# Last two gated products to GpSimd, the codes turned two steps earlier, the value scaling to ScalarE

## The chip, the cores and the metric

One core of one Trainium2 chip runs the whole program. The metric is the device time of one execution in microseconds (us), shown as the median of several runs. The engines are TensorE (PE; its weight loads are listed apart as PEld), VectorE (DVE), ScalarE (ACT), GpSimd (POOL) and SyncE (SP), which issues the transfers.

## What is computed

The reference normalises x (4 x 1024 tokens of 256), runs an attention whose value path uses only the diagonal of the softmax, runs a product-key layer of 16384 experts, and joins the two:

```python
xn = layernorm(x)
s = xn + mean_over_heads((diag(attn) * (xn @ WV_down)) @ WV_up)
q = xn @ Wq + bq                     # 8 heads, two halves each
v1, i1 = top_k(q1 @ K1.T, 10);  v2, i2 = top_k(q2 @ K2.T, 10)
vals, expert = top_k(all 100 sums, 10);  scores = softmax(vals)
h = gelu(xn . W_down[expert]) * scores
out = x + s * silu(sum of h * W_up[expert])
```

Since the keys reach only 64 x 64 experts, 4096 rows of the two expert tables matter.

## The kernel before, in words

A first phase (about 1000 us) finds, for each token and head, the diagonal of the attention's softmax and keeps it in `attn`. The change doesn't touch it.

The second phase works through the tokens in 16 groups of 256 (`GROUPS`, two tiles of 128, `GTILES`). It does not gather expert rows. It computes all 4096 experts densely and multiplies by a matrix of gates that is zero where an expert was not chosen. Per group:

* **Selection** on DVE (`select`, L717): 32 steps f. Steps 0 to 11 find the ten best keys of each half out of `sc`; step 12 forms the 27 candidate sums and their codes; steps 13 to 17 find the ten best sums; step 18 prepares the look-up; steps 19 to 27 look up the codes of the winners together with POOL (`look_up` L699, `candidate_codes` L349: DVE compares, POOL multiplies, DVE sums, eight times); step 28 splits the codes; step 29 ends with the softmax weights (`sel_ready`, L760).
* **Codes**: PE turns the three selected tables (`codes`, L982), ACT copies them out of PSUM (`take_codes`, L464), DVE makes the lower halves of the weights (`low_halves`, L768).
* **Gates** (16 sub-steps u): DVE writes one-hot matrices (`one_hot`, L775), PE multiplies them to gates (`token_gates`, L994), ACT copies them to SBUF (`take_gates`, L470). PE also computes the next group's queries and key scores here, the first two expert activations and half of the values. At u 3 DVE writes the output of the group before (`output`, L816), for which ACT has made the silu (`gate_products`, L501).
* **Experts**: 16 units s of two columns each. PE computes `activate` s (L1007), ACT applies gelu s into `act_h` (`gelu`, L483), the gated product s multiplies it by the gates into `gated`, and PE adds it to the sum (`mix` s, L1023). `act_h` and `gated` have two slots each, so gelu s needs product s - 2 done and product s needs mix s - 2 done.
* **Values**, in between: PE computes them for both tiles (`values`), DVE multiplies each head's 64 columns by its softmax diagonal into `v_sc` (`scale_values`, L798), PE turns them (`turn_values`, L1052), ACT copies them to `vT` (`take_values`, L477), PE raises them in four steps (`raise_values`, L1059).

The order is written out by hand: in the expert stage PE, ACT and DVE each go through steps f 0 to 31 of their own. On PE, mix s stands at step 2s and activate s + 2 at step 2s + 1 (`experts`, L1072). On ACT, gelu s stands at step 2s - 2 (`activate`, L492). On DVE the selection of the *next* group runs through the same steps (`turn`, L831). Constants say where the rest goes: `SCALE_AT` (13, 16) for DVE's scaling, `TURN_AT` (14, 20) and `RAISE_AT` (16, 22) for the two tiles on PE (ACT copies a tile two steps after its turn), `CODES_AT` 29 for the codes on PE, after mix 14 and before mix 15, `EXP_AT` 21 for the exponentials on ACT.

The gated products 0 to 8 are made on POOL (`gated_products`, L361, `POOL_UNITS` 9), which then does the eight lookups of the next group and copies the next group's input (`group_input`). Products 9 to 15 are made on DVE at its steps 18, 20, ... 30 (L836 to L841), each ahead of that step's selection. Semaphores are the only link between the engines; each engine executes its own list in order.

`v_sc` lies in the memory of the first tile's key scores `sc`, `vT` in that of the second; the silu lies in `act_h`.

The last of the 16 groups has no next group, so no selection and no codes.

Of the kernel before, what the change touches and what calls it, by code (L numbers as in the profile page):

```python
# [21 lines left out]
P = 128  # L22
# [4 lines left out]
HEADS, D = 16, 64  # L27
# [18 lines left out]
GTILES = GT // P  # L46
GROUPS = TOK // GT
SUB = 16
SUBS = GT // SUB
SIDE = 2  # L50
UNIT = 2
UNITS = LOW // UNIT
POOL_UNITS = 9
ROWS = GTILES * QH
HITS = 2 * TOPK
LOOKUPS = ROWS * TOPK // HITS
# [2 lines left out]
KEYS_PER_CHUNK, SUMS_PER_CHUNK = 14, 16  # L59


VALUES_AT, SCALE_AT, TURN_AT, RAISE_AT = 0, (13, 16), (14, 20), (16, 22)
NORM_AT, EXP_AT, CODES_AT = 29, 21, 29

# [41 lines left out]
def build(nc, x, wq, wk, wvd, wvu, fq, fb, k1, k2, w_up, w_down, out):  # L108
    with ExitStack() as ctx:
# [3 lines left out]
        def sem(name):  # L113
            return ctx.enter_context(nc.semaphore(name))
# [11 lines left out]
        attn = sb("attn", [P, NT, HEADS])  # L126
# [104 lines left out]
        sc_psum = sem("sc_psum")  # L231
        sc_taken = sem("sc_taken")
        pick_begun = sem("pick_begun")
        sums_begun = sem("sums_begun")
        hit_ready = sem("hit_ready")
        hit_coded = sem("hit_coded")
# [77 lines left out]
        @block.gpsimd  # L314
        def _(pool):
            nc.gpsimd.memset(keys[:, :], 0.0).then_inc(pool_zeroed, 1)
            nc.gpsimd.memset(ident[:, :], 0.0)
            nc.gpsimd.memset(ident_b[:, :], 0.0)
            nc.gpsimd.memset(triangle[:, :], 0.0).then_inc(pool_zeroed, 1)
            pool.wait_ge(pool_zeroed, 2)  # L320
            nc.gpsimd.affine_select(out=ident[:, :], in_=ident[:, :], compare_op=ALU.not_equal, fill=1.0,
                                    base=0, pattern=[[-1, P]], channel_multiplier=1).then_inc(consts_made, 1)
            nc.gpsimd.affine_select(out=ident_b[:, :], in_=ident_b[:, :], compare_op=ALU.not_equal, fill=1.0,
                                    base=0, pattern=[[-1, P]], channel_multiplier=1).then_inc(consts_made, 1)
            nc.gpsimd.affine_select(out=triangle[:, :], in_=triangle[:, :], compare_op=ALU.is_ge, fill=BIG,
                                    base=0, pattern=[[1, P]], channel_multiplier=-1).then_inc(consts_made, 1)
            pool.wait_ge(consts_made, 3)
            with pool.Fori(0, PAIRS) as p:
                for b in range(B):
                    it, odd = p * B + b, b % 2  # L330

                    pool.wait_ge(diag_done, it * BLOCKS + BLOCKS)
                    rows, cols = slice(b * SB, (b + 1) * SB), bass.ds(p * 2, 2)
                    for now, kept in ((low_now, lows), (sum_now, sums), (diag_now, diags)):
                        nc.gpsimd.tensor_copy(kept[:, rows, cols], now[:, odd, :, :]).then_inc(stats_kept[odd], 1)

            pool.wait_ge(attn_ready, 1)
            nc.gpsimd.iota(iota_p[:, :, :], pattern=[[1, NP], [0, SIDE]], base=0, channel_multiplier=0,
                           allow_small_or_imprecise_dtypes=True).then_inc(iotas_made, 1)
            nc.gpsimd.iota(iota_f[:, :, :], pattern=[[1, LOW], [0, SIDE]], base=0, channel_multiplier=0,  # L340
                           allow_small_or_imprecise_dtypes=True).then_inc(iotas_made, 1)
            nc.gpsimd.iota(iota_c[:, :, :], pattern=[[1, CAND], [0, HITS]], base=0, channel_multiplier=0,
                           allow_small_or_imprecise_dtypes=True).then_inc(iotas_made, 1)

            def group_input(g):
                pool.wait_ge(v_psum, g * GTILES)
                nc.gpsimd.tensor_copy(xg[:, :, :], xnT[:, :, bass.ds(g * GT, GT)]).then_inc(xg_ready, 1)

            def candidate_codes(n):  # L349

                for k in range(LOOKUPS):
                    rows = slice(k * HITS // TOPK, (k + 1) * HITS // TOPK)
                    pool.wait_ge(hit_ready, n * LOOKUPS + k + 1)
                    nc.gpsimd.tensor_tensor(  # L354
                        hit_code[:, k % 2, :, :].rearrange("p c (h k) -> p h k c", k=TOPK),
                        hit[:, k % 2, :, :].rearrange("p c (h k) -> p h k c", k=TOPK),
                        code[:, rows, :].rearrange("p h (o c) -> p h o c", o=1).broadcast_to([P, HITS // TOPK, TOPK, CAND]),
                        ALU.mult).then_inc(hit_coded, 1)


            def gated_products(g):  # L361
                pool.wait_ge(gates_taken, g * SUBS + SUBS)
                for s in range(POOL_UNITS):
                    pool.wait_ge(gelu_done, g * UNITS + s + 1)
                    if s >= 2:
                        pool.wait_ge(mixed, g * UNITS + s - 1)
                    nc.gpsimd.tensor_tensor(gated[:, s % 2, :, :], act_h[:, s % 2, :, :], gates[:, s * UNIT:s * UNIT + UNIT, :],  # L367
                                            ALU.mult).then_inc(gated_by_pool, 1)

            candidate_codes(0)  # L370
            group_input(0)
            for g in range(GROUPS - 1):
                gated_products(g)
                candidate_codes(g + 1)
                group_input(g + 1)
            gated_products(GROUPS - 1)


        @block.scalar
        def _(act):  # L380
# [88 lines left out]

            def take_gates(n, u):  # L470
                act.wait_ge(gates_psum, n * SUBS + u + 1)
                at = u % 2 * 512
                nc.scalar.mul(gates[:, :, u * SUB:(u + 1) * SUB].rearrange("p f t -> p t f"),  # L473
                              pair[1][:, at:at + SUB * LOW].rearrange("p (t f) -> p t f", f=LOW), 1.0 / W_SCALE
                              ).then_inc(gates_taken, 1)
# [6 lines left out]

            def gelu(g, s):  # L483
                act.wait_ge(h_psum, g * UNITS + s + 1)
                if s >= 2 + POOL_UNITS:
                    act.wait_ge(gated_ready, g * (UNITS - POOL_UNITS) + s - 1 - POOL_UNITS)
                elif s >= 2:
                    act.wait_ge(gated_by_pool, g * POOL_UNITS + s - 1)
                nc.scalar.activation(act_h[:, s % 2, :, :], pair[2][:, s % 2 * 512:s % 2 * 512 + UNIT * GT]  # L489
                                     .rearrange("p (k t) -> p k t", t=GT), ACT.Gelu).then_inc(gelu_done, 1)  # L490

            def activate(g, follows):  # L492
                for f in range(2, LOW):
                    if f % UNIT == 0 and f + UNIT < LOW:
                        gelu(g, f // UNIT + 1)
                    if f - 2 in TURN_AT:
                        take_values(g, TURN_AT.index(f - 2))
                    if follows and f == EXP_AT:
                        exponentiate(g + 1)
# [41 lines left out]
        def _(dve):  # L541
# [175 lines left out]
            def select(n, f):  # L717
# [11 lines left out]
                elif f == sums_from:  # L729
                    nc.vector.tensor_scalar(at_f[:, :, 0, :], best_at[:, :, 0, 0:TOPK], float(KEYS), None, ALU.mult)  # L730
                    nc.vector.tensor_copy(at_f[:, :, 1, :], best_at[:, :, 1, 0:TOPK])
                    pair_up(cand, best)
                    dve.drain()
                    pair_up(code, at_f)
                elif sums_from < f < codes_from:
                    k = (f - sums_from - 1) * SUMS_PER_CHUNK
# [26 lines left out]


            assert 2 * KEYS_PER_CHUNK <= 2 * ROWS and SUMS_PER_CHUNK <= ROWS and sums_from < SCALE_AT[0]
            assert codes_from < EXP_AT <= picked_from and picked_from + 2 <= CODES_AT

            def low_halves(n):  # L768

# [25 lines left out]
                                                   over(2 + half, LOW), ALU.mult)  # L795
                last.then_inc(hot_ready, 1)

            def scale_values(g, j):  # L798

                dve.wait_ge(v_psum, g * GTILES + j + 1)  # L800
                if j:
                    dve.wait_ge(vT_psum, g * GTILES + j)
                nc.vector.tensor_tensor(v_sc[:, :, :], pair[j][:, :].rearrange("p (n d) -> p n d", d=D),
                                        attn[:, bass.ds(g * GTILES + j, 1), :].rearrange("p o (n u) -> p (o n) u", u=1)
                                        .broadcast_to([P, HEADS, D]), ALU.mult).then_inc(v_scaled, 1)

            def normalised(g):

                dve.wait_ge(xin_loaded, g * 16 + 16)
# [21 lines left out]
            def turn(g, follows):  # L831
                for f in range(LOW):
                    if follows and f == 0:
                        select(g + 1, f)

                    if f % UNIT == 0 and f >= POOL_UNITS * UNIT:  # L836
                        s = f // UNIT
                        dve.wait_ge(gelu_done, g * UNITS + s + 1)
                        dve.wait_ge(mixed, g * UNITS + s - 1)
                        nc.vector.tensor_tensor(gated[:, s % 2, :, :], act_h[:, s % 2, :, :], gates[:, f:f + UNIT, :], ALU.mult  # L840
                                                ).then_inc(gated_ready, 1)  # L841
                    if f in SCALE_AT:
                        scale_values(g, SCALE_AT.index(f))
                    if f == NORM_AT:
                        normalised(g)
                    if f == sums_from:
# [24 lines left out]
        def _(pe):  # L871
# [147 lines left out]
                last.then_inc(h_psum, 1)  # L1019

            def mix(g, s, follows):
                if s < POOL_UNITS:
                    pe.wait_ge(gated_by_pool, g * POOL_UNITS + s + 1)  # L1023
                else:
                    pe.wait_ge(gated_ready, g * (UNITS - POOL_UNITS) + s + 1 - POOL_UNITS)
                if s == 0:
                    pe.wait_ge(y_ready, g * GTILES)
                    if follows:
# [106 lines left out]
```

## Time and profile before

| | us |
|---|---|
| median of 3 runs | 2808.35 (2807.75 to 2811.53) |
| profiled execution | 2808.25 |
| its span, first to last instruction | 2806.5 |
| busy: PE / DVE / ACT / POOL | 2274.9 / 2372.4 / 1350.6 / 428.0 |

The profile comes from one execution of its own, whose time lies beside its span. Start times count from the span's start. A row of the timeline gives the start, the duration, the engine, line and operation, output and inputs, the number of instructions merged in the row, and in brackets the idle time before it with the instruction that ended it. In PE's rows a float32 matmul counts twice (x8 is the four matmuls of one step), and the end of a matmul is modelled, so that consecutive rows overlap a little.

### The profile page before, as it was taken

Reading aid. Unit: us, or ns where it says so; the run is one execution under the profiler, and the core shown is the slowest. Engines: PE = TensorE matmul, PEld = TensorE weight load, DVE = VectorE, ACT = ScalarE, POOL = GpSimd, SP = SyncE. Lnnn points to the kernel's source line nnn. Section 1 sums busy time; section 2 is a strip of 40 time slices with the busy share of each in tenths; the row PEclk is TensorE's granted clock in tenths of the full one; section 3 lists DMA queues with packets and bytes.
Section 4 is the critical chain, followed back from the end, with each engine's and each line's share of the span. In section 5 each row is a group of like instructions: output and inputs, shape, how many; then the busy total and the mean of one; then the engine's idle time right before and its main releaser. Section 6 shows DMA issues by size and latency. Waiting matters only on the chain.

```text
span 2806.5 us, 49926 instructions
## 1 busy us (share of the span) xinstructions
PE 2274.9 (81%) x16736; PEld 1587.0 (57%) x16736; DVE 2372.4 (85%) x10660; ACT 1350.6 (48%) x2225; POOL 428.0 (15%) x398
## 2 busy tenths in 40 slices
PE   5877777877778419898898898898988988988979
PEld 3333333333333217677676776776876867767757
DVE  4777777777777699999999999999998999999981
ACT  2888888788888503423424334234234243342341
POOL 0000000000000012131231221211312312212121
PEclk9999999899998759999899998998998999999979
DMA  5000000000010000000000000000000000000000
GB/s 162 1 4 4 1 4 5 1 5 5 1 64 1 4 1 2 9 1 9 9 1 9 9 2 9 9 1 9 1 9 9 1 9 9 2 9 9 2 9 4
DMA packets 36332, 28.88 MB, mean 10 GB/s; under 512 B 22256, under 2 KB 35568, under 8 KB 35824
## 3 DMA queue, kind: packets, MB, share of 16 engines
q1 hardware_dynamic: 36080, 25.73, 3.0%
q8 instruction: 132, 2.16, 0.3%
q14 instruction: 120, 0.98, 0.1%
HBM read 21.53 MB, written 4.19 MB: 9 GB/s over the span
## 4 chain that ended last, share of the span: by engine, by line
DVE 55%; PE 27%; ACT 7%; issue 6%; DVEq 3%; DMA 1%; SPq 0%; POOL 0%; ACTq 0%; POOLq 0%
DVE hot_p L790 9%; DVE masked L629 7%; PE pair L1032 7%; PE pair L1017 6%; DVE hot_w L794 5%; PE pair L909 5%; DVE best_at L680 4%; DVE sc L682 4%; DVE best_at L686 3%; PE pair L1066 3%; DVE hot_f L788 3%; ACT sign L419 3%; PE pair L936 2%; DVE best L678 2%; DVE best L684 2%
## 5 line engine op out<-in xcount | busy, mean ns | idle before, releaser
L489 ACT ACTIVATE chunks<-pair 128x512 f32<-128x512 f32 x256 | 152.8, 597 | 850.2 <-PE pair L1017 850.1
L1032 PE MATMUL pair<-wup_sb,chunks 128*128 128x256 f32 x2048 | 496.6, 386 | 44.6 <-POOL chunks L367 24.4
L1017 PE MATMUL pair<-xnT,wdT 128*128 128x256 f32 x2048 | 488.0, 381 | 0.0
L936 PE MATMUL pair<-qT,gates 64*128 64x512 f32 (+3 forms) x1536 | 342.8, 552 | 165.5 <-DVE low_now L629 164.0
L1032 PEld LDWEIGHTS pair<-wup_sb,chunks 128*128 128x128 f32 x2048 | 390.8, 193 | 130.3 <-POOL chunks L367 37.6
L434 ACT ACTIVATE masked<-masked,low_now 128x768 f32<-128x768 f32 (+7 forms) x512 | 395.4, 772 | 127.4 <-DVE low_now L629 122.6
L629 DVE CUSTOM_DVE_ANT_0 masked<-pair,sign 128x768 f32<-128x768 f32 (+7 forms) x512 | 388.3, 758 | 69.0 <-issue 2.4
L1017 PEld LDWEIGHTS pair<-xnT,wdT 128*128 128x128 f32 x2048 | 385.4, 191 | 64.0 <-issue 15.5
L473 ACT ACTIVATE gates<-pair 128x512 f32<-128x512 f32 x256 | 270.8, 1058 | 267.8 <-PE pair L1004 267.6
L1004 PE MATMUL pair<-hot_w,hot_p 80*128 80x32 f16 x8192 | 253.6, 181 | 165.7 <-DVE hot_w L794 164.7
L1004 PEld LDWEIGHTS pair<-hot_w,hot_p 80*128 80x128 f16 x8192 | 237.7, 100 | 248.2 <-DVE hot_w L794 215.8
L367 POOL TENSOR_TENSOR chunks<-chunks,gates 128x512 f32<-128x512 f32 x144 | 181.9, 1268 | 1112.3 <-ACT gates L473 788.7
L936 PEld LDWEIGHTS pair<-qT,gates 64*128 64x128 f32 x1536 | 136.2, 195 | 327.6 <-issue 181.3
L790 DVE TENSOR_TENSOR hot_p<-iota_p,selT 80x2048 f16<-80x2048 f16 x256 | 311.0, 1215 | 0.0
L909 PE MATMUL pair<-xnT,wqk 128*128 128x512 f32 x512 | 245.1, 623 | 38.0 <-ACT qT L402 36.8
L354 POOL TENSOR_TENSOR hot_p<-hot_w,code 128x540 f32<-128x540 f16 x128 | 217.8, 1702 | 281.2 <-DVE hot_w L704 281.2
L419 ACT ACTIVATE sign<-pair 128x1024 bf16<-128x1024 f32 (+3 forms) x256 | 214.6, 851 | 44.7 <-PE pair L942 44.4
L610 DVE TENSOR_SCALAR sign<-sign 128x1024 bf16<-128x1024 bf16 (+3 forms) x256 | 96.0, 375 | 128.4 <-ACT sign L419 128.4
L794 DVE TENSOR_TENSOR hot_w<-hot_f,selT 80x512 f16<-80x512 f16 x512 | 192.1, 415 | 0.0
L909 PEld LDWEIGHTS pair<-xnT,wqk 128*128 128x128 f32 x512 | 95.8, 197 | 142.6 <-issue 97.9
L709 DVE TENSOR_REDUCE chosen<-hot_p 128x20 f32<-128x540 f32 x128 | 155.1, 1212 | 10.2 <-POOL hot_p L354 10.2
L588 DVE CUSTOM_DVE_ANT_0 on_diag<-masked,ident 128x128 f32<-128x128 f32 x512 | 144.2, 285 | 9.2 <-ACT masked L434 9.2
(117 smaller groups left out, 2940.6 us busy)
## 6 DMA issues: line engine op xcount, KB each, us to landing
gates<-in_L_attn_inputs_dram SPq DMA_DIRECT2D x4, 1024.0 KB, 9.7
wup_sb<-in_L_ffn_W_down_dram SPq DMA_DIRECT2D x1, 4096.0 KB, 18.5
wup_sb<-in_L_ffn_W_up_dram SPq DMA_DIRECT2D x1, 4096.0 KB, 13.4
x_in<-in_L_attn_inputs_dram SPq DMA_DIRECT2D x16, 256.0 KB, 2.7
out_dram<-y SPq DMA_DIRECT2D x16, 256.0 KB, 2.2
wvu_sb<-in_L_attn_WV_up_dram SPq DMA_DIRECT2D x1, 1024.0 KB, 18.6
wvd_sb<-in_L_attn_WV_down_dram SPq DMA_DIRECT2D x2, 512.0 KB, 18.5
wqk<-in_L_attn_WQ_dram SPq DMA_DIRECT2D x16, 64.0 KB, 2.1
```

The source lines that it names most:

```text
L354: nc.gpsimd.tensor_tensor(hit_code[:, k % 2, :, :].rearrange("p c (h k) -> p h k c", k=TOPK), hit[:, k % 2, :, :].rearrange("p c (h k) -> ...
L419: nc.scalar.activation(sign[:, n % MASK_SLOTS, 0:w], pair[k][:, c:c + w], ACT.Sign).then_inc(signs_ready, 1)
L434: nc.scalar.activation(masked[:, n % MASK_SLOTS, 0:w], masked[:, n % MASK_SLOTS, 0:w], ACT.Exp, bias=low_now[:, odd, i, h:h + 1], scale=-1 ...
L473: nc.scalar.mul(gates[:, :, u * SUB:(u + 1) * SUB].rearrange("p f t -> p t f"), pair[1][:, at:at + SUB * LOW].rearrange("p (t f) -> p t f" ...
L629: nc.vector.tensor_tensor_reduce(out=masked[:, n % MASK_SLOTS, 0:w], in0=pair[k][:, c:c + w], in1=sign[:, slot, 0:w], scale=1.0, scalar=3. ...
L790: nc.vector.tensor_tensor(hot_p[0:CODES, u % 2, :, :, :], each(iota_p[:, :, :], NP), over(0, NP), ALU.is_equal)
L794: last = nc.vector.tensor_tensor(hot_w[0:CODES, u % 2, half, :, :, :], hot_f[:, u % 2, :, :, :], over(2 + half, LOW), ALU.mult)
L909: last = nc.tensor.matmul(pair[projected(1 - odd)][:, half * 512:(half + 1) * 512], wqk[:, kind, c, :], xnT[:, c, at:at + 512], start=(c = ...
L936: last = nc.tensor.matmul(pair[k][:, c + at:c + at + m], kT[h * D:(h + 1) * D, odd, i * P:(i + 1) * P], qT[h * D:(h + 1) * D, odd, i * P + ...
L1004: last = nc.tensor.matmul(pair[1][:, at:at + LOW], hot_p[0:CODES, u % 2, t // SIDE, :, t % SIDE], hot_w[0:CODES, u % 2, half, t // SIDE, : ...
L1017: last = nc.tensor.matmul(pair[2][:, at:at + GT], wdT[:, c, f, :], xnT[:, c, bass.ds(g * GT, GT)], start=(c == 0), stop=(c == NC - 1))
L1032: last = nc.tensor.matmul(pair[3][:, j * 512:j * 512 + E], gated[:, s % 2, f % UNIT, j * P:(j + 1) * P], wup_sb[:, f, :], start=(f == 0), ...
```

## The change

Gated products 14 and 15 go from DVE to POOL, which makes them after the lookups. The codes are turned at PE's step 27, so ahead of mix 14 and mix 15. The scaling of the values goes from DVE to ACT: 16 products of 128x64 per tile, one for each head, in two halves of eight, at ACT's steps 15 and 16 for the first tile, 20 and 21 for the second. PE's turns go to steps 17 and 22, its raising steps to 19 to 22 and 24 to 27. ACT waits for a new signal of DVE (`top_begun`, inside step 12, when the key scores are no longer read) before it overwrites `v_sc`, and, before the first gates of a group, for POOL's products of the group before.

```diff
-POOL_UNITS = 9
+BY_POOL = tuple(s in (0, 1, 2, 3, 4, 5, 6, 7, 8, 14, 15) for s in range(UNITS))
+POOL_UNITS = sum(BY_POOL)
+def gated_before(s, pool):
+    return sum(BY_POOL[u] == pool for u in range(s))
-VALUES_AT, SCALE_AT, TURN_AT, RAISE_AT = 0, (13, 16), (14, 20), (16, 22)
-NORM_AT, EXP_AT, CODES_AT = 29, 21, 29
+VALUES_AT, SCALE_AT, TURN_AT, RAISE_AT = 0, (15, 20), (17, 22), (19, 24)
+NORM_AT, EXP_AT, CODES_AT = 29, 21, 27
...
-            def gated_products(g):
-                pool.wait_ge(gates_taken, g * SUBS + SUBS)
-                for s in range(POOL_UNITS):
+            def gated_products(g, units):
+                if units[0] == 0:
+                    pool.wait_ge(gates_taken, g * SUBS + SUBS)
+                for s in units:
...
+            first_units = [s for s in range(9) if BY_POOL[s]]
+            last_units = [s for s in range(9, UNITS) if BY_POOL[s]]
             for g in range(GROUPS - 1):
-                gated_products(g)
+                gated_products(g, first_units)
                 candidate_codes(g + 1)
+                gated_products(g, last_units)
                 group_input(g + 1)
...
             def take_gates(n, u):
                 act.wait_ge(gates_psum, n * SUBS + u + 1)
+                if u == 0:
+                    act.wait_ge(gated_by_pool, n * POOL_UNITS)
...
+            def scale_values(g, j, half):
+                if half == 0:
+                    act.wait_ge(v_psum, g * GTILES + j + 1)
+                    if j:
+                        act.wait_ge(vT_psum, g * GTILES + j)
+                    if j == 0 and g < GROUPS - 1:
+                        act.wait_ge(top_begun, g + 2)
+                for n in range(half * HEADS // 2, (half + 1) * HEADS // 2):
+                    last = nc.scalar.mul(v_sc[:, n, :], pair[j][:, n * D:(n + 1) * D],
+                                         attn[:, g * GTILES + j, n:n + 1])
+                if half:
+                    last.then_inc(v_scaled, 1)
             def activate(g, follows):
                 for f in range(2, LOW):
+                    for j in range(GTILES):
+                        if f - SCALE_AT[j] in (0, 1):
+                            scale_values(g, j, f - SCALE_AT[j])
                     if f % UNIT == 0 and f + UNIT < LOW:
                         gelu(g, f // UNIT + 1)
...
                     pair_up(cand, best)
                     dve.drain()
+                    dve.sem_inc(top_begun, 1)
                     pair_up(code, at_f)
...
-            def scale_values(g, j):
-                dve.wait_ge(v_psum, g * GTILES + j + 1)
-                if j:
-                    dve.wait_ge(vT_psum, g * GTILES + j)
-                nc.vector.tensor_tensor(v_sc[:, :, :], pair[j][:, :].rearrange("p (n d) -> p n d", d=D),
...
-                    if f % UNIT == 0 and f >= POOL_UNITS * UNIT:
+                    if f % UNIT == 0 and not BY_POOL[f // UNIT]:
...
-                    if f in SCALE_AT:
-                        scale_values(g, SCALE_AT.index(f))
...
             def mix(g, s, follows):
-                if s < POOL_UNITS:
-                    pe.wait_ge(gated_by_pool, g * POOL_UNITS + s + 1)
+                if BY_POOL[s]:
+                    pe.wait_ge(gated_by_pool, g * POOL_UNITS + gated_before(s + 1, True))
                 else:
-                    pe.wait_ge(gated_ready, g * (UNITS - POOL_UNITS) + s + 1 - POOL_UNITS)
+                    pe.wait_ge(gated_ready, g * (UNITS - POOL_UNITS) + gated_before(s + 1, False))
```

## Rows read from the trace of the kernel before

**Rows 1.** The page, part 1: busy time, share of the span, instructions.

```profile
PE 2274.9 (81%) x16736; PEld 1587.0 (57%) x16736; DVE 2372.4 (85%) x10660; ACT 1350.6 (48%) x2225; POOL 428.0 (15%) x398
```

**Rows 2.** The page, part 4: the chain that ended last, shares by engine.

```profile
DVE 55%; PE 27%; ACT 7%; issue 6%; DVEq 3%; DMA 1%; SPq 0%; POOL 0%; ACTq 0%; POOLq 0%
```

**Rows 3.** Timeline of PE, one quiet turn, 2358 to 2470 us.

```profile
2359.20 0.82 PE L989 MATMUL pair<-ident,best 128*80 128x128 f32 x6
...
2363.75 0.97 PE L1004 MATMUL pair<-hot_w,hot_p 80*128 80x32 f16 x32 [2.00 <-DVE hot_w L794]
...
2433.94 1.04 PE L1055 MATMUL pair<-ident,sc 128*128 128x128 f32 x8
...
2438.30 1.13 PE L1066 MATMUL pair<-wvu_sb,sc 128*128 128x256 f32 x4
2439.27 1.89 PE L1017 MATMUL pair<-xnT,wdT 128*128 128x256 f32 x8
2440.99 1.03 PE L1066 MATMUL pair<-wvu_sb,sc 128*128 128x256 f32 x4
2443.69 1.99 PE L1032 MATMUL pair<-wup_sb,chunks 128*128 128x256 f32 x8 [1.67 <-DVE chunks L840]
...
2467.25 1.89 PE L1032 MATMUL pair<-wup_sb,chunks 128*128 128x256 f32 x8
2468.97 0.82 PE L989 MATMUL pair<-ident,best 128*80 128x128 f32 x6
```

**Rows 4.** Timeline of DVE, the same turn, 2426 to 2475 us.

```profile
2428.64 0.81 DVE L693 TENSOR_TENSOR code<-hot_w 128x160 f32<-128x160 f32 x5
...
2429.51 1.22 DVE L803 TENSOR_TENSOR sc<-pair,attn 128x1024 f32<-128x1024 f32 x1
2430.82 1.50 DVE L678 MAX8 vals<-cand 128x8 f32<-128x27 f32 x16
...
2442.97 0.67 DVE L840 TENSOR_TENSOR chunks<-chunks,gates 128x512 f32<-128x512 f32 x1
...
2455.05 1.23 DVE L840 TENSOR_TENSOR chunks<-chunks,gates 128x512 f32<-128x512 f32 x1
...
2467.87 0.33 DVE L760 TENSOR_TENSOR best<-top_w,w_sum 128x160 f32<-128x160 f32 x1
...
2470.78 0.42 DVE L771 SCALAR_TENSOR_TENSOR selT<-pair,selT 80x256 f16<-80x256 f32 x1 [1.98 <-ACT selT L468]
```

**Rows 5.** Timeline of ACT, the same turn: gelu 8.

```profile
2432.42 0.60 ACT L489 ACTIVATE chunks<-pair 128x512 f32<-128x512 f32 x1 [2.86 <-PE pair L1017]
```

**Rows 6.** Timeline of POOL, the same turn: product 8, two of the lookups.

```profile
2433.09 1.27 POOL L367 TENSOR_TENSOR chunks<-chunks,gates 128x512 f32<-128x512 f32 x1 [2.18 <-ACT chunks L489]
...
2454.08 1.65 POOL L354 TENSOR_TENSOR hot_p<-hot_w,code 128x540 f32<-128x540 f16 x1 [0.37 <-DVE hot_w L704]
...
2461.72 1.65 POOL L354 TENSOR_TENSOR hot_p<-hot_w,code 128x540 f32<-128x540 f16 x1 [1.15 <-DVE hot_w L704]
```

**Rows 7.** Groups of ACT's instructions by line and shape: busy us, mean ns of one.

```profile
L452 ACT ACTIVATE chunks<-pair,fb_sb 128x256 f32<-128x256 f32 x64 | 26.8, 470 | 21.9 <-PE pair L966 21.8
...
L383 ACT ACTIVATE sd<-sd 128x32 f32<-128x32 f32 x1 | 0.2, 229 | 25.0 <-DVE sd L554 25.0
```

**Rows 8.** Timeline of PE in three other turns: mix 9, mix 0, mix 9.

```profile
1118.26 1.99 PE L1032 MATMUL pair<-wup_sb,chunks 128*128 128x256 f32 x8 [0.34 <-DVE chunks L840]
...
1740.71 3.42 PE L1032 MATMUL pair<-wup_sb,chunks 128*128 128x256 f32 x8 [1.53 <-POOL chunks L367]
...
1890.22 2.76 PE L1032 MATMUL pair<-wup_sb,chunks 128*128 128x256 f32 x8 [1.90 <-DVE chunks L840]
```

**Rows 9.** Stretches, columns: us, busy of PE, PEld, DVE, ACT, POOL, granted clock, DMA.

```profile
1890.20:1894.50 4.30, 4.28 (x13) 3.47 (x14) 4.08 (x6) 0.00 (x0) 2.80 (x2) 0.63 0.00 0
2443.70:2469.00 25.30, 25.30 (x121) 22.07 (x122) 23.32 (x33) 6.79 (x9) 14.17 (x9) 1.00 0.00 1
```

More of the change, by code:

```diff
@@ L233, in build @@
         pick_begun = sem("pick_begun")
+        top_begun = sem("top_begun")
         sums_begun = sem("sums_begun")
@@ L372, in _ @@
             for g in range(GROUPS - 1):
-                gated_products(g)
+                gated_products(g, first_units)
                 candidate_codes(g + 1)
+                gated_products(g, last_units)
                 group_input(g + 1)
-            gated_products(GROUPS - 1)
+            gated_products(GROUPS - 1, first_units)
+            gated_products(GROUPS - 1, last_units)
         @block.scalar
@@ L484, in gelu @@
                 act.wait_ge(h_psum, g * UNITS + s + 1)
-                if s >= 2 + POOL_UNITS:
-                    act.wait_ge(gated_ready, g * (UNITS - POOL_UNITS) + s - 1 - POOL_UNITS)
+                if s >= 2 and not BY_POOL[s - 2]:
+                    act.wait_ge(gated_ready, g * (UNITS - POOL_UNITS) + gated_before(s - 1, False))
                 elif s >= 2:
-                    act.wait_ge(gated_by_pool, g * POOL_UNITS + s - 1)
+                    act.wait_ge(gated_by_pool, g * POOL_UNITS + gated_before(s - 1, True))
                 nc.scalar.activation(act_h[:, s % 2, :, :], pair[2][:, s % 2 * 512:s % 2 * 512 + UNIT * GT]
                                      .rearrange("p (k t) -> p k t", t=GT), ACT.Gelu).then_inc(gelu_done, 1)
+            def scale_values(g, j, half):
[10 more added lines that the diff above has]
+                    last.then_inc(v_scaled, 1)
             def activate(g, follows):
                 for f in range(2, LOW):
+                    for j in range(GTILES):
+                        if f - SCALE_AT[j] in (0, 1):
+                            scale_values(g, j, f - SCALE_AT[j])
                     if f % UNIT == 0 and f + UNIT < LOW:
@@ L765, in _ @@
             assert 2 * KEYS_PER_CHUNK <= 2 * ROWS and SUMS_PER_CHUNK <= ROWS and sums_from < SCALE_AT[0]
-            assert codes_from < EXP_AT <= picked_from and picked_from + 2 <= CODES_AT
+            assert codes_from < EXP_AT <= picked_from
             def low_halves(n):
@@ L796, in one_hot @@
                 last.then_inc(hot_ready, 1)
-            def scale_values(g, j):
-                dve.wait_ge(v_psum, g * GTILES + j + 1)
-                if j:
-                    dve.wait_ge(vT_psum, g * GTILES + j)
-                nc.vector.tensor_tensor(v_sc[:, :, :], pair[j][:, :].rearrange("p (n d) -> p n d", d=D),
-                                        attn[:, bass.ds(g * GTILES + j, 1), :].rearrange("p o (n u) -> p (o n) u", u=1)
-                                        .broadcast_to([P, HEADS, D]), ALU.mult).then_inc(v_scaled, 1)
             def normalised(g):
```

## The prediction

> **What bounds the kernel now.** I read the page first. DVE is busy 85% of the span and PE 81% [rows 1], and the chain that ended last runs 55% on DVE and 27% on PE [rows 2]: no engine alone is the bound, so the stages must be read one at a time. The change touches only the turns of the 16 groups, so I took one quiet turn, from the codes at 2359.20 to those at 2468.97 (109.8 us) [rows 3], and read its timeline engine by engine. What is to be seen: DVE sets the first part. It makes the one-hots, then works through its selection up to step 18 (f 18) without a pause. PE runs its steps 0 to 17 beside it and arrives first: it stands idle for 1.67 us in front of mix 9, and the releaser is the product on DVE (L840) [rows 3]. From there to the codes PE sets the pace: it is busy 25.30 us of 25.30 [rows 9], and DVE, done with step 29 at 2468.20, then waits 1.98 us for ScalarE's copies of the codes [rows 4]. So a turn is "DVE to its step 18, then PE from mix 9 to the codes, then ACT's copies", and what counts is when DVE reaches step 18 and how much PE has to do after that.
>
> **The scale products leave DVE.** DVE spent 1.22 us on each of two, at its steps 13 and 16; the first takes 1.31 from its start to that of the next instruction, of which 0.09 is a drain and a signal [rows 4]. Both lie ahead of step 18 on DVE, on the path. I take 2 x 1.22 = 2.44 us, with 2.62 as the other end. Added on DVE is one signal inside step 12 (`top_begun`); the trace has no row for one alone, the 0.09 bounds it above and zero below, and I take 0.06. DVE reaches step 18 **2.38 us earlier**, at 2440.6 instead of 2442.97, and mix 9 could start at 2441.31 instead of 2443.69.
>
> **Is PE there by then?** The turning of the first values moves from step 14 to 17, both ahead of mix 9. Two of its raising steps move behind mix 9. From start to start the first takes 0.97 (2438.30 to 2439.27), where its row says 1.13: about 0.17 of a row overlaps what follows. The second so takes 1.03 - 0.17 = 0.86 [rows 3]; in all 1.83. So PE arrives at 2442.02 - 1.83 = 2440.19 and still waits 1.1 us for DVE. In three turns PE restarts at a low clock at mix 0 (mix 0 takes 3.42 us at 1740.71, and likewise at 1962.76 and 2184.81) and shows no idle time at mix 9 [rows 8]: there PE leads, and the start comes 1.83 earlier and no more. In the first turn the idle time is 0.34 [rows 8]: PE would arrive at 1116.09, DVE at 1115.88, so mix 9 gains 2.17.
>
> **After mix 9.** Ahead of the codes, mix 14 drops out (2467.25 to 2468.97, 1.72) [rows 3] and the two raising steps come in (1.83): 0.11 us more. Moving the codes from step 29 to 27 so gains nothing by itself; it pays for the raising steps. The codes come 2.38 - 0.11 = **2.27 us earlier**, at 2466.70.
>
> **ScalarE's 32 small products a turn.** No row shows a 128x64 product with a scale from memory. Nearest are 0.229 us (128x32) and 0.470 us (128x256 with a bias from memory) [rows 7]; between them by width, 0.26, and both ends stay for the range. Sixteen follow gelu 8, which ends at 2433.02 [rows 5]: 4.2 us, done by 2437.2, while PE turns the values at 2440.19 - 0.87 = 2439.3 (the turning row's 1.04 less 0.17) [rows 3]. Cost nothing, covered by PE's steps 15 to 17. Without that cover, at 0.470 each, they end at 2440.5, gelu 9 (0.60) behind them at 2441.1, and the product of mix 9 starts 0.6 us late: 9 us over 15 turns. The second sixteen lie between gelus 10 to 12, where DVE asks for gelu 12 only at 2455.05 - 2.38 [rows 4]; cost nothing at either end. The page "ScalarE: Activation LUTs" of the Trainium skill (section "What ACT_TABLE_LOAD costs") gives 186 ns, 93 for a pointer operand and 0.833 per element, less 93 where instructions follow each other; an estimate of 0.24 us by it, and the sum stays as it is. The wait on `top_begun` stands ahead of gelu 9 on ACT's queue, and PE waits for that; DVE leaves step 12's first half at 2428.64 [rows 4], 4.4 us before ACT asks. Nothing.
>
> **Products 14 and 15 move to POOL.** On DVE, 14 stood in step 28 (0.67, as the one of step 18 [rows 4]) and 15 lay in the wait for the codes: DVE finishes step 29 at 2468.20 - 2.38 - 0.67 = 2465.15, 1.55 us ahead of PE's codes. That is worth nothing on the path, only margin. On POOL a product takes 1.27 [rows 6]. It stands behind the eight lookups, the last of which began at 2461.72 and took 1.65 [rows 6], so about 2459.3 to 2461.0 now; product 14 needs activate 14, which three raising steps and two steps of 1.72 separate from the codes (2466.70 - 2.58 - 3.44 = 2460.7), then 0.17 of overlap and gelu 14's 0.60; it ends near 2462.8, long before mix 14 at 2467.4. Product 15: activate 15 ends at 2465.84 (0.86 of raising before the codes), gelu 15 at 2466.6, product from 2466.7 to 2468.0; PE reaches mix 15 at 2466.70 + 0.66 + 1.72 = 2469.1. Covered, by 1.1 us. Queued behind it on POOL is only the copy of the next group's input, which is used late in the next gates. ACT's new wait ahead of the first gates ends with product 15, before the gates are ready. Two mixes now lie between the codes and the first gates instead of one: PE had 2.00 us of idle time there [rows 3], of which 1.72 is used up and 0.28 is left.
>
> Here a rule speaks against the change. The rows: a lookup runs on POOL from 2454.08 to 2455.73, and DVE's product from two SBUF tiles, begun at 2455.05, takes 1.23 us where it takes 0.67 alone [rows 4, 6]. "SBUF — State Buffer" of the Trainium skill, section "Who interferes with whom", says that VectorE with two SBUF inputs and GpSimd share one pair of ports, whole instruction by whole instruction, and the second to come is blocked; the trace agrees. For the sum, product 14 could hold DVE up to 1.27 in steps 27 to 29, within the 1.55 of margin; product 15 ends 0.5 us before `low_halves` (2470.78 - 2.27 = 2468.51). So the sum keeps 2776; were product 15 to stand across `low_halves`, it would be the 2793 of the first rival.
>
> **Sum.** Fifteen turns carry a selection; the last has DVE free and PE back to back, and changes by nothing. Eleven turns x 2.27 = 25.0, three x (1.83 - 0.11) = 5.2, the first 2.06: 32.2 us. The profiled execution took 2808.25 us (span 2806.5), 0.1 from the median 2808.35. Forecast **2776**, 1.1% less. What a measurement can tell from no change is about 0.2%, 5.6 us.
>
> **Rivals.**
> *The ports cost DVE time.* If gelu 15 comes 0.5 us or more late, product 15 stands across `low_halves` and holds DVE up to 1.27 us on the path. The turn then gains 1.0, in all 15 us: 2793. For: 1.23 against 0.67 above. Against: the 0.5 of margin, and a DVE that is idle while product 15 runs. Chance 0.12.
> *POOL is locked out (slower).* If product 15 misses the gap after the codes, that is, slips by 1.8 us, the one-hots take the ports one after another. It gets in only when DVE stops, at the third one-hot, which needs the first gates done. A one-hot takes 2.3 us (the first gates start 2363.75 - 2359.20 = 4.55 after the codes, `low_halves` 1.81 after them and for 0.42 [rows 3, 4]), so POOL begins 1.81 + 0.42 + 4.6 = 6.8 us after the codes. Then DVE stands for the product, mix 15 and the gates: 1.27 + 1.72 + 0.97 = 4.0 us a turn. 15 x (4.0 - 2.27) = 26 us more than before: 2834. For: each engine waits out a whole instruction of the other, as above. Against: POOL's lookup runs its 1.65 beside a busy DVE [rows 6]. Chance 0.08.
> *It doesn't do what it says.* If ACT waited for `top_begun`, DVE's saving would come back as a late gelu 9; that needs step 12 to be 4.4 us later. Or DVE's step 29 comes 2.3 us past the 1.55 of margin, and PE waits at the codes for the time gained. Either leaves about 2808. Chance 0.05.
> *PE's clock.* In three turns mix 9 restarts slowly, as at 1890.22 after 1.90 us of idle time [rows 8]: the granted clock there is 0.63 over 4.3 us, between the levels of 1.2 and 2.4 GHz, where the quiet turn has 1.00 [rows 9]; mix 9 takes 2.76 instead of 1.99 [rows 3, 8]. That is 4.3 x 0.37 = 1.6 us of work, and 1.8 with the longer idle time (1.90 against 1.67). I keep three such turns. With idle times down to 1.1 they may vanish: 5.4 less, 2771. If all twelve turns led by DVE restarted so, nine more: 16 more, 2792. Both belong to the forecast's own range.
>
> **How the numbers follow.** The forecast has 0.75, the ports 0.12, no change 0.05, slower 0.08; faster by over 0.2% is the first two. Low end: no slow restarts (5 us less), the three turns led by PE led by DVE (1.6) and 1.31 for each scale product (0.18 a turn, 2.7), 2766. High end: the ports' 2793, which also holds the dear ScalarE (2785) and the clock's 2792: 2794.
>
> **What would show it.** Right: L803 gone from DVE; mix 9 idle about 1.1 us and released by L840; the quiet turn 107.5 us from codes to codes; the idle time before the first gates 0.3; ACT's new products under 0.4 each. Wrong: PE idle at the codes or at the turning of the values; POOL's last products over 1.4 us or starting after `low_halves`; the first gates waiting for mix 15; `low_halves` over 0.42.

## The result, and the profile after

| kernel | median us (lowest to highest, runs) | ratio to the kernel before (95% interval) |
|---|---|---|
| before | 2808.05 (2802.96 to 2811.53, 4) | |
| after | 2764.22 (2763.56 to 2766.88, 4) | 0.9854 (0.9842 to 0.9866) |

The medians differ by 43.8 us; 32 were forecast, and the median after lies 1.8 us below the stated range. The profiled execution of after took 2766.88 us, the longest of its four, so the two traces differ by 41.4 us and not by 43.8.

The page of after, its part 1 (busy us, share, instructions) and the first line of its part 4 (the chain that ended last, by engine):

```profile
PE 2257.7 (82%) x16736; PEld 1582.5 (57%) x16736; DVE 2319.6 (84%) x10596; ACT 1455.1 (53%) x2737; POOL 468.6 (17%) x430
...
DVE 50%; PE 33%; ACT 7%; issue 6%; DVEq 3%; DMA 1%; POOL 0%; SPq 0%; ACTq 0%; POOLq 0%
```

DVE's busy time falls by 52.8 us against [rows 1], ACT's rises by 104.5 and POOL's by 40.6, while the time falls by 41.4: what an engine is relieved of says little by itself. The quiet turn from the codes at 2109.40 says more. PE's timeline, to be held against [rows 3]:

```profile
2109.40 0.82 PE L1012 MATMUL pair<-ident,best 128*80 128x128 f32 x6
...
2189.30 1.04 PE L1078 MATMUL pair<-ident,sc 128*128 128x128 f32 x8
2191.62 1.99 PE L1055 MATMUL pair<-wup_sb,chunks 128*128 128x256 f32 x8 [1.28 <-DVE chunks L865]
...
2216.04 1.03 PE L1089 MATMUL pair<-wvu_sb,sc 128*128 128x256 f32 x4
2216.90 0.82 PE L1012 MATMUL pair<-ident,best 128*80 128x128 f32 x6
2217.56 3.62 PE L1055 MATMUL pair<-wup_sb,chunks 128*128 128x256 f32 x16
2221.45 0.97 PE L1027 MATMUL pair<-hot_w,hot_p 80*128 80x32 f16 x32 [0.27 <-DVE hot_w L828]
```

The turn takes 107.50 us, where the quiet one before took 109.77. Mix 9 still waits for DVE (1.28 us against 1.67). The way from mix 9 to the codes is as long as before, 25.28 us: mix 14 (1.72) is out of it and two raising steps (0.87 each, from start to start) are in it. Both mixes behind the codes (x16) fit ahead of the first gates, with 0.27 of idle time left of 2.00.

DVE in the same turn, against [rows 4]:

```profile
2190.88 0.68 DVE L865 TENSOR_TENSOR chunks<-chunks,gates 128x512 f32<-128x512 f32 x1
2192.01 0.33 DVE L774 TENSOR_TENSOR top_w<-vals 128x160 f32<-128x160 f32 x1 [0.45 <-issue]
...
2215.55 0.33 DVE L794 TENSOR_TENSOR best<-top_w,w_sum 128x160 f32<-128x160 f32 x1
2218.71 0.42 DVE L805 SCALAR_TENSOR_TENSOR selT<-pair,selT 80x256 f16<-80x256 f32 x1 [2.83 <-ACT selT L482]
```

Step 18 comes 81.48 us after the codes of the turn before, 83.77 before the change: 2.29 earlier. Step 29 ends at 2215.88, 1.02 ahead of PE's codes, and DVE then waits 2.83 us.

ACT and POOL in the same turn, against [rows 5, 6]:

```profile
2182.59 0.60 ACT L505 ACTIVATE chunks<-pair 128x512 f32<-128x512 f32 x1 [2.86 <-PE pair L1040]
2183.09 3.37 ACT L517 ACTIVATE sc<-pair,attn 128x64 f32<-128x64 f32 x16
```

```profile
2216.91 1.27 POOL L377 TENSOR_TENSOR chunks<-chunks,gates 128x512 f32<-128x512 f32 x1 [3.91 <-ACT chunks L505]
```

Sixteen scale products take 3.37 us, 0.20 each from start to start (a single one lasts 0.354 in the mean: they overlap). They end at 2186.46, and PE turns the values at 2189.30. POOL's last product, product 15, is done at 2218.18, 0.5 us ahead of `low_halves`.

Product 14 on POOL does cost DVE something. In the next turn it and DVE's cast of step 28 meet:

```profile
2319.83 1.28 POOL L377 TENSOR_TENSOR chunks<-chunks,gates 128x512 f32<-128x512 f32 x1 [0.44 <-ACT chunks L505]
```

```profile
2320.72 0.49 DVE L781 CAST best_at<-chosen 128x160 int32<-128x160 f32 x1
```

The cast ends 0.1 us after the product. In eleven of the fifteen turns it takes 0.44 to 0.49 us, in the other four, and in every turn of the kernel before, 0.24. Those four are the turns in which DVE is idle for 0.45 us in step 18, as in the one shown above, so that the cast starts only when the product is done.

### The profile page after: what moved, and what is told of

It is laid out like the page before. It is cut to its first block, busy times and chain, and to the rows that moved or that the text cites. A ratio compares the mean times of both kernels' runs of the same rounds, so it can differ in the third digit from the quotient of the medians.

```text
span 2765.1 us, 50437 instructions
## 1 busy us (share of the span) xinstructions
PE 2257.7 (82%) x16736; PEld 1582.5 (57%) x16736; DVE 2319.6 (84%) x10596; ACT 1455.1 (53%) x2737; POOL 468.6 (17%) x430
## 3 DMA queue, kind: packets, MB, share of 16 engines
q14 instruction: 124, 1.02, 0.1%
## 4 chain that ended last, share of the span: by engine, by line
DVE 50%; PE 33%; ACT 7%; issue 6%; DVEq 3%; DMA 1%; POOL 0%; SPq 0%; ACTq 0%; POOLq 0%
DVE hot_p L824 9%; PE pair L1040 8%; PE pair L1055 8%; DVE masked L662 7%; DVE hot_w L828 5%; PE pair L932 5%; PE pair L1089 4%; DVE best_at L713 3%; DVE sc L715 3%; DVE best_at L719 3%; DVE hot_f L822 3%; PE pair L959 3%; ACT sign L433 3%; DVE best L711 2%; ACT masked L448 2%
## 5 line engine op out<-in xcount | busy, mean ns | idle before, releaser
L1055 PE MATMUL pair<-wup_sb,chunks 128*128 128x256 f32 x2048 | 489.1, 383 | 40.1 <-POOL chunks L377 24.3
L377 POOL TENSOR_TENSOR chunks<-chunks,gates 128x512 f32<-128x512 f32 x176 | 222.4, 1267 | 1095.5 <-ACT gates L489 680.5
L344 POOL COPY lows<-low_now 128x16 f32 x32 | 6.6, 207 | 936.1 <-DVE diag_now L621 936.1
```

Source lines behind the costliest of these rows:

```text
L1055: last = nc.tensor.matmul(pair[3][:, j * 512:j * 512 + E], gated[:, s % 2, f % UNIT, j * P:(j + 1) * P], wup_sb[:, f, :], start=(f == 0), ...
```

## The experiments

The theory: a turn is DVE to its step 18, then PE from mix 9 to the codes. The scaling pays in the first part, the earlier codes in the second, and the two products pay nothing themselves. Rivals: it is the products' leaving DVE that pays; or the time comes from TensorE's clock.

| kernel | median us (lowest to highest, runs) | ratio to before (95% interval) |
|---|---|---|
| scale_only | 2790.36 (2787.07 to 2793.10, 4) | 0.9935 (0.9916 to 0.9955) |
| products_codes_only | 2787.37 (2785.99 to 2791.05, 4) | 0.9932 (0.9914 to 0.9950) |
| dve_products | 2767.53 (2761.49 to 2768.92, 4) | 0.9859 (0.9841 to 0.9876) |
| codes_29 | 2786.83 (2786.32 to 2792.42, 4) | 0.9932 (0.9912 to 0.9952) |
| pool_9 | 2743.73 (2738.94 to 2756.51, 5) | 0.9784 (0.9763 to 0.9805) |
| idle_04 | 2770.30 (2768.71 to 2772.79, 4) | 0.9864 (0.9849 to 0.9879) |
| idle_08 | 2789.16 (2782.21 to 2790.83, 4) | 0.9929 (0.9910 to 0.9948) |
| idle_16 | 2787.87 (2786.51 to 2789.09, 4) | 0.9934 (0.9917 to 0.9950) |

All edits are against the changed kernel.

**scale_only: the scaling alone.**

```diff
-BY_POOL = tuple(s in (0, 1, 2, 3, 4, 5, 6, 7, 8, 14, 15) for s in range(UNITS))
+BY_POOL = tuple(s < 9 for s in range(UNITS))
-NORM_AT, EXP_AT, CODES_AT = 29, 21, 27
+NORM_AT, EXP_AT, CODES_AT = 29, 21, 29
...
-                if units[0] == 0:
+                if units and units[0] == 0:
```

> Scaling on ScalarE with the new turning and raising steps, but products 14 and 15 stay on VectorE and the codes at step 29. My theory (the turn is VectorE to step 18, then TensorE from mix 9 to the codes): mix 9 starts as early as in the changed kernel, but mix 14 (1.72 us) stands ahead of the codes again, so a quiet turn takes 109.2 us against 107.5, and the run 2764 + 15 x 1.72 = 2790 us; idle time before mix 9 about 1.3 us and no slow restart there, if the slow restarts hang on that idle time. Rival (they hang on the 2.0 us of idle time before the first gates, which this kernel has again): three or more turns with a slow restart, 2795 to 2798. Rival (moving the codes is worth nothing): 2764.

Measured 2790.36. From 1797.84 to 1907.07 a turn takes 109.23 us, mix 9 waits 1.27, and none of the fifteen restarts slowly at mix 9 although the idle time before the first gates is 2.00 us again. The way from mix 9 to the codes takes 27.01 us: of DVE's 2.3 us a turn the raising steps behind mix 9 eat 1.7, as long as the codes stay behind mix 14.

**codes_29: the whole change, the codes at step 29.**

```diff
-NORM_AT, EXP_AT, CODES_AT = 29, 21, 27
+NORM_AT, EXP_AT, CODES_AT = 29, 21, 29
```

> The whole change except that the codes are turned at step 29 again, behind mix 14. My theory: mix 14 (1.72 us) stands ahead of the codes in each of 15 turns: 2764 + 26 = 2790 us, the same as with the products on VectorE. Rival (the codes wait for VectorE's step 29 anyway): 2764 to 2768.

Measured 2786.83, 22.6 us more than the whole change (15 x 1.72 = 25.8 expected), and the same as scale_only within the intervals. The traces tell it more sharply. Ahead of the first codes lies a stretch that none of these edits is aimed at, and the first codes start between 1029.0 and 1035.0 us in the ten traces of this case. From the first codes to the last, codes_29 takes 1638.42 us, scale_only 1638.45 and the whole change 1613.61: 24.8 apart. The two steps by which the codes move are worth half of the result.

**dve_products: the whole change, but products 14 and 15 stay on DVE.**

```diff
-BY_POOL = tuple(s in (0, 1, 2, 3, 4, 5, 6, 7, 8, 14, 15) for s in range(UNITS))
+BY_POOL = tuple(s < 9 for s in range(UNITS))
...
-                if units[0] == 0:
+                if units and units[0] == 0:
```

> The whole change except that products 14 and 15 stay on VectorE (steps 28 and 30), codes at step 27. My theory: they lie in VectorE's margin ahead of the codes (1.0 us in the changed kernel, of which product 14 takes 0.7) and in its wait behind them, so the time is that of the changed kernel, 2764 us within 4. Rival (taking the products off VectorE is itself worth time, about 0.7 us a turn or both of them): 2774 to 2785.

Measured 2767.53, 0.9859 against 0.9854 for the whole change: no difference that these runs can tell. From the first codes to the last the trace takes 1613.62 us, the whole change 1613.61, and a quiet turn 107.51 against 107.50. The move that the title names first is one that the change doesn't need. Without product 14 on POOL the cast of step 28 takes 0.24 us in every turn: it is that product which holds it in the changed kernel.

**products_codes_only: without the scaling's move.** Scaling back on DVE, with the old places:

```diff
-VALUES_AT, SCALE_AT, TURN_AT, RAISE_AT = 0, (15, 20), (17, 22), (19, 24)
+VALUES_AT, SCALE_AT, TURN_AT, RAISE_AT = 0, (13, 16), (14, 20), (16, 22)
...
-                    for j in range(GTILES):
-                        if f - SCALE_AT[j] in (0, 1):
-                            scale_values(g, j, f - SCALE_AT[j])
...
+                    if f in SCALE_AT:
+                        scale_values(g, SCALE_AT.index(f))
```

> Products 14 and 15 on GpSimd and the codes at step 27, but the scaling stays on VectorE at steps 13 and 16 with the old turning and raising steps. My theory: mix 9 starts no earlier than before the change (idle time there 1.7 us), the codes come 1.72 us earlier after it, less some 0.3 us in which TensorE waits for step 29 of VectorE; 2808 - 15 x 1.4 = 2787 us, with about three slow restarts at mix 9 left. Rival (the slow restarts hang on the idle time before the first gates, which is short here): none left, 2782. Rival (only the scaling matters): 2808.

Measured 2787.37, the number forecast, but by a sum of other terms, and so in part by luck. PE's timeline, two of its turns:

```profile
1659.16 1.99 PE L1063 MATMUL pair<-wup_sb,chunks 128*128 128x256 f32 x8 [1.80 <-DVE chunks L871]
...
1683.33 0.85 PE L1020 MATMUL pair<-ident,best 128*80 128x128 f32 x6 [0.45 <-DVE best L791]
...
1947.33 3.67 PE L1063 MATMUL pair<-wup_sb,chunks 128*128 128x256 f32 x8 [1.52 <-POOL chunks L377]
...
2010.85 0.85 PE L1020 MATMUL pair<-ident,best 128*80 128x128 f32 x6 [0.47 <-DVE best L791]
```

PE now waits at the codes, 0.45 us, for DVE's step 29: DVE is the bound throughout the turn. A turn takes 109.1 us, 0.7 less than the quiet one before, not 1.4: 10 us over 15 turns, where 21 were forecast. About 6 us more come from the turns with a slow restart at mix 9, of which there are none here, where three were forecast to stay. The rest lies mostly ahead of the first codes, which start at 1029.64 here and at 1034.99 in the trace before. Instead mix 0 restarts slowly in 14 of the 15 turns (3.67 us above). That costs nothing: the turn with a quick mix 0, 1574.27 to 1683.33, takes 109.06, and the one with the slow one, 1901.69 to 2010.85, 109.16. PE makes it good inside its wait for DVE.

The two parts alone gain 16.6 and 19.6 us against before (2806.94 in their runs), 36 together, and the whole 43.8. The sum hides how little each does alone, since each also has the gain from the slow restarts that are gone, which the whole has only once. By quiet turns the parts gain 0.54 and 0.7 us and the whole 2.27. Each alone is stopped by the other engine: scale_only by PE's mix 14, products_codes_only by DVE's step 29.

**pool_9: the idle time before mix 9 taken away.** Product 9 on POOL as well:

```diff
-BY_POOL = tuple(s in (0, 1, 2, 3, 4, 5, 6, 7, 8, 14, 15) for s in range(UNITS))
+BY_POOL = tuple(s in (0, 1, 2, 3, 4, 5, 6, 7, 8, 9, 14, 15) for s in range(UNITS))
-            first_units = [s for s in range(9) if BY_POOL[s]]
-            last_units = [s for s in range(9, UNITS) if BY_POOL[s]]
+            first_units = [s for s in range(10) if BY_POOL[s]]
+            last_units = [s for s in range(10, UNITS) if BY_POOL[s]]
```

> The changed kernel with product 9 on GpSimd as well, so that TensorE no longer waits for VectorE in front of mix 9. My theory: the 1.28 us of idle time there goes, the codes come that much earlier (VectorE's step 29 comes 0.7 earlier too and stays just ahead): 2764 - 15 x 1.28 = 2745 us. Rival (VectorE's step 29 becomes the bound at the codes): TensorE waits at the codes, gain about 0.7 us a turn, 2754. Rival (the port shared by VectorE and GpSimd eats it): 2764 or more.

Measured 2743.73, 20.5 us less than the changed kernel (19 expected): the fastest of all, 2.2% below the kernel before. PE in one turn, then its stretch from mix 0 to the codes (us, busy of PE, PEld, DVE, ACT and POOL, granted clock), and the page's chain:

```profile
2090.96 0.82 PE L1012 MATMUL pair<-ident,best 128*80 128x128 f32 x6
...
2136.26 1.99 PE L1055 MATMUL pair<-wup_sb,chunks 128*128 128x256 f32 x8 [1.53 <-POOL chunks L377]
...
2196.93 0.82 PE L1012 MATMUL pair<-ident,best 128*80 128x128 f32 x6
```

```profile
2136.26:2196.93 60.67, 60.67 (x280) 51.77 (x281) 57.56 (x380) 19.62 (x51) 26.20 (x18) 1.00 0.01 1
```

```profile
PE 51%; DVE 31%; ACT 8%; issue 6%; DVEq 2%; POOL 1%; DMA 1%; SPq 0%; ACTq 0%; POOLq 0%
```

The turn is 105.97 us, PE has no gap between mix 0 and the codes, and the chain has gone over to PE, 51% against 33%. The turn is shorter by 1.53 us, not only by the 1.28 of idle time: without a gap the rows before and after it overlap.

**idle_04, idle_08 and idle_16: DVE's way to step 18 made longer.** One, two and four products that nobody reads, ahead of step 18 (the edit of idle_08):

```diff
+        spare = sb("spare", [P, 2, E])
...
                     if follows and f > 0:
                         select(g + 1, f)
+                    if follows and f == 17:
+                        nc.vector.tensor_tensor(spare[:, 0, :], wvu_sb[:, 0, :], wvu_sb[:, 1, :], ALU.mult)
+                        nc.vector.tensor_tensor(spare[:, 1, :], wvu_sb[:, 2, :], wvu_sb[:, 3, :], ALU.mult)
```

> The changed kernel with one idle product (128x256, some 0.38 us) added on VectorE ahead of step 18; its result is used nowhere. My theory: every one of the 15 turns gets longer by it, 2764 + 6 = 2770 us, and the idle time before mix 9 becomes 1.65 us. Slow restarts: if they come only at idle times of 1.9 us or more, none at mix 9. Rival (VectorE's way to step 18 is not the bound): 2764.

> As idle_04 with two such products, some 0.76 us. My theory: 2764 + 11 = 2775 us from the delay itself, idle time before mix 9 about 2.05 us, and if the length of that idle time decides on the clock, slow restarts at mix 9 in three or more turns, each 1.6 us: 2780 to 2797. Rival (the idle time before the first gates or the place in the turn decides): none, 2775. Rival (VectorE's way to step 18 is not the bound): 2764.

> As idle_08 with four such products; two of them made a turn 0.9 us longer, so four make it 1.8 and the idle time before mix 9 about 3.1 us: 2764 + 27 = 2791 us without any slow restart at mix 9. If the length of the idle time alone decides, every turn whose mix 0 ran at full clock restarts slowly at mix 9, at 1.6 us each: six or more of them, 2801 to 2815. If something else decides (in idle_04 one mix 9 came back at full clock after 3.04 us), about as many as in idle_08 or fewer, 2791 to 2799.

idle_04 measured 2770.30, 6.1 us more: what is added on DVE ahead of step 18 is paid in full. The quiet turn takes 107.84 us instead of 107.50, 0.34 more, and one such product takes 0.32 from its start to that of the next instruction. idle_08 measured 2789.16, 25 us more. Of this the delay explains some 15 x 0.7 = 10 (the idle time before mix 9 grows from 1.28 to 1.96). In its trace five turns restart slowly at mix 9, where three did before the change; at 1.68 each (below) they are 8 more. From the first codes to the last its trace is 22.1 us longer than that of the changed kernel, and what the 10 and the 8 leave of that lies in turns that restart slowly at mix 0: nine of its fifteen do, three in the changed kernel. idle_16, with twice the delay, is no slower than idle_08: 2787.87. A quiet turn takes 109.10 us there, 1.6 more than in the changed kernel, and 15 x 1.6 = 24 is about its whole loss. PE's timeline at mix 9 in the two kernels, and the stretch behind it (columns as above):

```profile
1330.79 2.66 PE L1059 MATMUL pair<-wup_sb,chunks 128*128 128x256 f32 x8 [2.12 <-DVE chunks L866]
```

```profile
1330.79:1335.10 4.31, 4.31 (x13) 3.55 (x14) 4.11 (x6) 0.58 (x3) 2.83 (x2) 0.64 0.00 0
```

```profile
1770.89 1.99 PE L1061 MATMUL pair<-wup_sb,chunks 128*128 128x256 f32 x8 [2.63 <-DVE chunks L866]
```

```profile
1770.89:1775.20 4.31, 4.31 (x20) 3.82 (x21) 4.10 (x6) 0.63 (x3) 2.83 (x2) 1.00 0.00 0
```

After 2.12 us of idle time mix 9 comes back at a granted clock of 0.64 (idle_08), after 2.63 at full clock (idle_16), as after 3.04 in one turn of idle_04. From mix 9 to the codes the turn with the slow restart takes 26.97 us (1330.79 to 1357.76), a quick one 25.29: the restart costs 1.68. So the theory that the length of the idle time decides has fallen: over all traces of this case, mix 9 restarted slowly in 8 of 9 turns with 1.90 to 2.12 us of idle time ahead of it, in none with 1.85 or less, and in none of the six with 2.6 or more.

## Why the prediction was right, and where it was not

**What bounds a turn: right.** idle_04 shows DVE's way to step 18 to be paid in full, codes_29 PE's way from mix 9 to the codes. pool_9 takes away the wait between the two and gains it, and 0.25 us a turn besides.

**The scaling's move: right.** Step 18 came 2.29 us earlier (2.38 forecast), mix 9 waited 1.28 (1.1 forecast). In the second part the codes came 25.28 us after mix 9 as before (0.11 more forecast, since 0.97 was taken for one of the two raising steps, which took 0.87). Together 2.27 a quiet turn, the forecast's figure: 109.77 to 107.50. That it is met to the hundredth is luck: two misses of about 0.1 cancel.

**ScalarE's price: covered, as forecast.** 0.20 us from start to start (0.26 taken); the products end 2.8 us ahead of the turning. The estimate from the Trainium skill's page "ScalarE: Activation LUTs", section "What ACT_TABLE_LOAD costs", was 0.24; the trace has 0.20.

**The moved products: worth nothing by themselves, as forecast**, and shown by dve_products. The margin at the codes was 1.15 to 1.17 us in eleven turns where 1.55 was forecast; 0.20 to 0.25 of the missing time is the cast that POOL's product 14 holds. In the other four it was 1.02 or 1.03, as in the turn shown: there DVE is idle for 0.45 us in step 18, where it is idle for 0.09 elsewhere, and the trace names no releaser for it.

**The ports: a cost inside the margin, as forecast, and none in the last product.** Product 14 held DVE for 0.20 to 0.25 us in eleven turns (up to 1.27 was allowed for). Product 15 ran from 2216.91 to 2218.18, while DVE waited. The rule of the Trainium skill's page "SBUF — State Buffer", section "Who interferes with whom", that the second to come is blocked, agrees with DVE's 1.23 us beside a lookup [rows 4]. Neither rival built on it came about: `low_halves` took 0.42 and the first gates waited for the one-hots, not for mix 15.

**The clock: the step that missed.** "I keep three such turns" was wrong. Before, three turns restarted slowly at mix 9 [rows 8] and took 111.8 to 111.9 us; after the change no turn did, and the three gained 12.4 us, 5.6 beyond the 2.27 each. "They may vanish" stood in the text as a case of 5.4 us, not as the forecast: the price was right, the choice was not. Those 5.6 are the larger part of the 9.2 us by which the traces' 41.4 exceeds the 32.2. A second miss is the four turns with a slow restart at mix 0 before: they gained 3.0 more than forecast, as only the first of them still has it. (Three of them were taken to have no idle time at mix 9; the trace has 0.10 to 0.12 us there.) The eight others gained 0.9 less, the most in two where mix 0 now restarts slowly. Another 1.5 comes from ahead of the first and behind the last codes (0.4 and 1.0), where nothing had been forecast. The range's low end, 2766, had allowed for both misses together; the trace's 2766.88 lies inside it, the median does not.

The slow restarts go with an idle time of about 2 us before mix 9: idle_08, which brings that idle time back, brings five of them back, and scale_only and codes_29, with at most 1.55 us, have none. Why a longer idle time doesn't bring them is open, and so is what sets them off at mix 0, where the idle time is 1.52 or 1.53 us in slow and in quick turns alike. So what the clock does at a restart could not have been forecast from the idle time alone.

## What to carry to other kernels

Where two engines lead a loop one after the other, ask of each edit in which part it saves, and look at what it moves into the other part: here a saving on DVE was worth 2.3 us a turn only because the codes moved ahead of a mix and made room for the steps that the saving had pushed behind. A step that lies in a wait can be moved off an engine for nothing, and gains nothing. The engine that waits at the hand-over (1.28 us at mix 9) shows where the next edit goes: one product more on the idle engine was worth another 20 us.

## What the runs showed that was not expected

A wait of PE can cost more than its length, in a band: mix 9 restarted at a granted clock of 0.60 to 0.64 over the next 4.3 us in 8 of 9 turns after 1.90 to 2.12 us, and at 1.00 after 2.6 to 3.0 us. A slow restart is free where PE has slack behind it: at mix 0 it occurs in 14 of 15 turns of products_codes_only, and the turn is as long as one without, 109.16 against 109.06 us. And a few executions of one kernel differ by several microseconds (2738.94 to 2756.51 for pool_9), so a term of 5 us was at the edge of what could be forecast or told apart by the medians. Up to 6 us of such differences between two traces lie ahead of the first codes, where no edit is aimed; the stretch from the first codes to the last shows dve_products and the whole change alike (1613.62 and 1613.61 us), where the medians differ by 3.3.
